# The last layer of a graph network: its gather and scatter phase replaced by a product with a dense count matrix

### Which function is being tuned?

```python
h = jnp.maximum(_layernorm(x), 0.0)
x = x + segment_sum(edge_weight[:, None] * h[src], dst) @ W0.T + b0     # first
h = jnp.maximum(_layernorm(x), 0.0)
for i in range(5):                                                      # convolutions
    W = (ssp(rbf @ fw1[i] + fb1[i]) @ fw2[i] + fb2[i]) * C[:, None]
    agg = segment_sum((h @ lin1_w[i])[src] * W, dst) / denom
    h = layernorm_affine(h + ssp(agg) @ lin2_w[i] + lin2_b[i])
x = x + h
h = jnp.maximum(_layernorm(x), 0.0)
alpha = jnp.tanh((h @ w_dst)[dst] + (h @ w_src)[src] + gate_b[0])       # gated
e = alpha * d[dst] * d[src] * edge_weight
x = x + segment_sum(h[src] * e[:, None], dst)
h = jnp.maximum(_layernorm(x), 0.0)
x = x + segment_sum(h[src], dst) @ W3.T + b3                            # last
```

### Which lines change?

The last stage sums the rows of `h` by edge with no weight, so its sum is a product of `h` with a matrix of edge counts, source by destination. The changed kernel builds that matrix (`adj`, 128 x 25 x 3,360 floats in HBM) and drops the gathers of the last phase.

In the first phase and the five convolutions it takes units of 256 edges: VectorE makes one-hot matrices of a unit (source lane, and source tile with the place among 20 destinations), TensorE multiplies them, and VectorE adds the 128 x 500 product to a slab in SBUF, which SyncE loads from `adj` and stores again after each 2 groups of edges. The first phase takes 6 slabs (48 units), each convolution 4 (32 units). `adj` is zeroed by five DMAs at the start. In the gated phase SyncE loads `adj` tile by tile, and TensorE multiplies each finished tile of `h` by 6 banks of 512 destinations, four such products behind the sums of each group; the remaining 53 columns, the last tile and the linear layer follow at the end. The semaphores that count gathers are set back after each phase.

```diff
+UNIT = 2 * P
+UNITS = GROUP // UNIT
+SPREAD = 20
+SLAB = 131
+SLAB_GROUPS = 2
+SLABS = GROUPS // SLAB_GROUPS
+SLAB_UNITS = SLAB_GROUPS * UNITS
+CELLS = TILES * SPREAD
+ADJ_W = 3360
+HI = 4096
+assert SLABS * SLAB_GROUPS == GROUPS and CELLS <= 512 and TILES * SLAB <= NPAD + WIN
+assert N_NODES <= ADJ_W - SLAB and SPREAD + N_NODES < HI
+FIRST_SLABS = 6
+CONV_SLABS = (SLABS - FIRST_SLABS) // DEPTH
+assert FIRST_SLABS + DEPTH * CONV_SLABS == SLABS
+SLAB_SLOTS = 6
+FIRST_SLOT_UNITS = (0, 0, 2, 2, 2, 2)
+CONV_SLOT_UNITS = (0, 2, 1, 2, 1, 2)
+assert sum(FIRST_SLOT_UNITS) == sum(CONV_SLOT_UNITS) == SLAB_UNITS
+FIRST_SLOT_AT = 14
+MAX_PASSES = -(-N_NODES // SPREAD) + 1
+BANK = 512
+BANKS = N_NODES // BANK
+REST = N_NODES - BANKS * BANK
+ADJ_RING = 3
+FILLS = 5
+DENSE_PER_GROUP = 4
...
+        def first_units(g):
+            s = g - FIRST_SLOT_AT
+            if not 0 <= s < FIRST_SLABS * SLAB_SLOTS:
+                return []
+            k, at = divmod(s, SLAB_SLOTS)
+            before = sum(FIRST_SLOT_UNITS[:at])
+            return [(k, before + n) for n in range(FIRST_SLOT_UNITS[at])]
+
+        def conv_units(g):
+            s = g // 2 - 1
+            if g % 2 or not 0 <= s < CONV_SLABS * SLAB_SLOTS:
+                return []
+            k, at = divmod(s, SLAB_SLOTS)
+            before = sum(CONV_SLOT_UNITS[:at])
+            return [(k, before + n) for n in range(CONV_SLOT_UNITS[at])]
+
+        FIRST_SLAB_LOAD = FIRST_SLOT_AT - 1
+        FIRST_SLAB_END = {FIRST_SLOT_AT + SLAB_SLOTS * (k + 1): k for k in range(FIRST_SLABS)}
+        CONV_SLAB_LOAD = 0
+        CONV_SLAB_END = {2 * SLAB_SLOTS * (k + 1) + 1: k for k in range(CONV_SLABS)}
+        assert max(*FIRST_SLAB_END, *CONV_SLAB_END) < GROUPS
+
+        dense_at = {}
+        at = 0
+        for b in range(MID):
+            for t in BLOCK_TILES[b]:
+                for n in range(BANKS):
+                    at = max(at, DENSE_PER_GROUP * (DONE_AT[b] + 2))
+                    dense_at.setdefault(min(at // DENSE_PER_GROUP, GROUPS), []).append((t, n))
+                    at += 1
+        dense_end = {t: g for g, items in dense_at.items() for t, n in items if n == BANKS - 1}
...
+                def load_slab(k):
+                    at = sp.value_load(origin[0:1, k:k + 1], min_val=0, max_val=ADJ_W - SLAB)
+                    sp.dma_start(slab[:, :, :], adj[:, :, bass.ds(at, SLAB)]).then_inc(slab_in, 16)
+                    return at
+
+                def store_slab(at):
+                    sp.wait_ge(slab_full, 1)
+                    sp.sem_inc(slab_full, -1)
+                    sp.dma_start(adj[:, :, bass.ds(at, SLAB)], slab[:, :, :]).then_inc(slab_out, 16)
+                    sp.wait_ge(slab_out, 16)
+                    sp.sem_inc(slab_out, -16)
...
+                            if g == load_at:
+                                if p == 0:
+                                    sp.wait_ge(adj_zeroed, 16 * FILLS)
+                                sp.wait_ge(slab_may_load, 1)
+                                sp.sem_inc(slab_may_load, -1)
+                                slab_at = load_slab(slabs[0])
+                            if g in end_at:
+                                k = end_at[g]
+                                store_slab(slab_at)
+                                if k + 1 < len(slabs):
+                                    slab_at = load_slab(slabs[k + 1])
+                                else:
+                                    sp.sem_inc(slabs_stored, 1)
...
+                def load_adj(t):
+                    for part, first, end in adj_tile[t % ADJ_RING]:
+                        sp.dma_start(part, adj[:, t, first * BANK:end * BANK]).then_inc(adj_in[t % ADJ_RING], 16)
+
+                def gated_phase(p):
+                    sp.wait_ge(buffers_free, 1)
+                    sp.sem_inc(buffers_free, -1)
+                    for part, ts in rest_parts:
+                        sp.dma_start(part[:, 0:len(ts) * REST].rearrange("p (t e) -> p t e", e=REST),
+                                     adj[:, ts[0]:ts[-1] + 1, BANKS * BANK:N_NODES]).then_inc(rest_in, 16)
+                    with sp.Fori(0, n_pass):
+                        for t in range(ADJ_RING):
+                            load_adj(t)
+                        t = ADJ_RING
+                        for g in range(GROUPS):
+                            relay(g)
+                            while t < TILES and dense_end.get(t - ADJ_RING, GROUPS) < g:
+                                adj_may_load()
+                                load_adj(t)
+                                t += 1
...
+                for n in range(FILLS):
+                    part = slice(n * TILES // FILLS, (n + 1) * TILES // FILLS)
+                    sp.dma_start(adj[:, part, :].rearrange("p t (r e) -> p (t r) e", e=480),
+                                 no_edges.unsqueeze(1).broadcast_to([P, TILES // FILLS * (ADJ_W // 480), 480]))\
+                      .then_inc(adj_zeroed, 16)
...
-                phase(DEPTH + 1, tables[DEPTH % 2], after_edges(2))
-                sp.sem_inc(table_ready, 1)
-                phase(DEPTH + 2, out, after_edges(1))
-
+                gated_phase(DEPTH + 1)
...
+                        pool.wait_ge(all_relayed, 1)
+                        pool.sem_inc(all_relayed, -1)
+                        pool.inc_swdge_sem(gathers, [halves_of(s) * HALF * 16 for s in range(RING)], mode="sub")\
+                            .then_inc(gathers_zero, 1)
+                        pool.inc_swdge_sem([gathers_last], [HALF * 16], mode="sub").then_inc(gathers_zero, 1)
 
                 for p in range(DEPTH + 1):
                     gather(tables[p % 2], D)
                 gather(table2, ROW2)
-                gather(tables[DEPTH % 2], D)
...
+                def unit_sums(units):
+                    for at in range(len(units)):
+                        pe.wait_ge(unit_ones, 1)
+                        pe.sem_inc(unit_ones, -1)
+                        for c in range(2):
+                            mm = pe.matmul(unit_ps[at], unit_lanes[2 * at + c], unit_cells[2 * at + c],
+                                           start=(c == 0), stop=(c == 1))
+                        mm.then_inc(unit_full, 1)
+
+                def units_taken(units):
+                    if units:
+                        pe.wait_ge(unit_taken, len(units))
+                        pe.sem_inc(unit_taken, -len(units))
+
+                def dense(items):
+                    for t, n in items:
+                        if n == 0:
+                            if BLOCK_TILES[t // 2][0] == t:
+                                pe.wait_ge(h_full, 1)
+                                pe.sem_inc(h_full, -1)
+                            loads = 16 * len(adj_tile[t % ADJ_RING])
+                            pe.wait_ge(adj_in[t % ADJ_RING], loads)
+                            pe.sem_inc(adj_in[t % ADJ_RING], -loads)
+                        mm = pe.matmul(dense_ps[n], y[:, t, :], adj_bank(t, n), start=(t == 0), stop=False)
+                        if n == BANKS - 1:
+                            mm.then_inc(adj_used, 1)
...
+                            dense(dense_at.get(g, []))
+                        dense([(t, n) for t in BLOCK_TILES[MID] for n in range(BANKS)])
+                        pe.wait_ge(rest_in, 16 * len(rest_parts))
+                        for t in range(TILES - 1):
+                            pe.matmul(rest_ps, y[:, t, :], adj_rest(t), start=(t == 0), stop=False)
+                        last_nodes()
...
+                    def last_tile(n):
+                        pe.matmul(dense_ps[n], y[:, t, :], adj_bank(t, n), start=False, stop=True).then_inc(dense_full, 1)
+
+                    def out_linear(b):
+                        pe.wait_ge(agg_full, 1)
+                        pe.sem_inc(agg_full, -1)
+                        if b == 1:
+                            pe.wait_ge(rest_taken, 1)
+                            pe.sem_inc(rest_taken, -1)
+                        if b > 1:
+                            pe.wait_ge(out_taken, 1)
+                            pe.sem_inc(out_taken, -1)
+                        for k, tile in enumerate(BLOCK_TILES[b]):
+                            mm = pe.matmul(out_ps[b % 2][:, k * P:(k + 1) * P], last_agg[:, TILE_AT[tile]:TILE_AT[tile] + P],
+                                           w3T[:, :], start=True, stop=True)
+                        mm.then_inc(lin_full, 1)
+
+                    pe.matmul(rest_ps, y[:, t, :], adj_rest(t), start=False, stop=True).then_inc(rest_full, 1)
+                    last_tile(0)
+                    last_tile(1)
+                    for n in range(2, BANKS):
+                        out_linear(2 * n - 4)
+                        last_tile(n)
+                        out_linear(2 * n - 3)
+                    for b in range(2 * BANKS - 4, BLOCKS):
+                        out_linear(b)
...
+                            unit_sums(conv_units(g + 1))
```

(154 more changed lines are left out.)

249 lines of the change are left out of this document (167 added, 82 removed).

### What does the profiler show before the change?

The page is one execution under the profiler, slowest core; times in us unless marked ns, Lnnn a source line. Parts: engine busy times, 40 slices in busy tenths (PEclk is TensorE's granted clock), DMA queues, the critical chain, the costliest instruction groups (busy, mean ns, idle before and its releaser), DMA issues. The chain is left out here.

```text
span 4392.0 us, 56303 instructions
## 1 busy us (share of the span) xinstructions
PE 2484.7 (57%) x13164; PEld 2218.7 (51%) x13164; DVE 2259.8 (51%) x7546; ACT 2152.2 (49%) x5584; POOL 3200.3 (73%) x3339
## 2 busy tenths in 40 slices
PE   2554556766566665666657666577763333333344
PEld 2544446656455654666546665466653333333333
DVE  3332256666666665666666666677763333322221
ACT  2444346665466555666556665566654455500000
POOL 5777767777677776777767777677775777767776
PEclk8555567777677776777667777667565555555555
DMA  6333222222222222222222221222211222212121
GB/s 131 102 100 99 77 66 67 70 72 58 67 69 70 68 58 67 69 71 68 58 69 66 71 71 54 70 69 68 70 52 42 57 58 57 57 49 56 55 56 53
DMA packets 193646, 297.44 MB, mean 68 GB/s; under 512 B 81669, under 2 KB 116194, under 8 KB 193302
## 3 DMA queue, kind: packets, MB, share of 16 engines
q0 software_dynamic: 106496, 219.17, 18.5%
q10 hardware_dynamic: 33974, 57.75, 4.6%
q1 hardware_dynamic: 52832, 16.73, 1.6%
HBM read 272.15 MB, written 21.27 MB: 67 GB/s over the span
## 5 line engine op out<-in xcount | busy, mean ns | idle before, releaser
L599 POOL DMA_INDIRECT rows<-table,staged_src x3328 | 3193.7, 960 | 1175.7 <-issue 892.3
L771 PE MATMUL pD<-scatter,msg 128*128 128x80 f32 x4160 | 753.3, 357 | 589.1 <-PEq L769 589.0
L771 PEld LDWEIGHTS pD<-scatter,msg 128*128 128x128 f32 x4160 | 713.2, 267 | 662.2 <-issue 662.1
L692 PE MATMUL pD<-scatter,rows 128*128 128x80 f32 x2496 | 573.3, 424 | 660.1 <-PEq L684 355.8
L763 PE MATMUL pC<-fw,hidden 128*128 (+1 forms) x4160 | 813.3, 371 | 234.6 <-PEq L761 233.3
L763 PEld LDWEIGHTS pC<-fw,hidden 128*128 128x128 f32 x4160 | 758.1, 279 | 271.3 <-issue 271.0
L692 PEld LDWEIGHTS pD<-scatter,rows 128*128 128x128 f32 x2496 | 545.8, 331 | 685.3 <-issue 685.3
L909 ACT ACTIVATE scatter<-onehot,c_e 128x80 f32<-128x80 bf16 x2080 | 549.5, 346 | 557.1 <-ACTq L907 557.1
L1132 DVE TENSOR_SCALAR onehot<-win,dst_rel 128x80 bf16<-128x80 f32 x2912 | 555.4, 284 | 32.2 <-DVEq L1061 32.1
L1349 DVE TENSOR_TENSOR msg<-msg,rows 128x512 f32<-128x512 f32 x520 | 336.8, 689 | 358.4 <-DVEq L1143 354.2
L1139 DVE COPY staged_src<-src_i 128x8 int32<-128x8 int32 x416 | 81.1, 195 | 748.8 <-DVEq L1151 748.8
(11 more groups left out here) (198 smaller groups left out, 1755.1 us busy)
## 6 DMA issues: line engine op xcount, KB each, us to landing
rows<-table,staged_src POOLq DMA_INDIRECT x3328, 2.5
basis<-basis_d ACTq DMA_DIRECT2D x130, 256.0 KB, 2.8
table<-node_rows SPq DMA_DIRECT2D x66, 128.0 KB, 1.8
msg<-in_edge_weight_dram ACTq DMA_DIRECT2D x54, 128.0 KB
basis_d<-basis ACTq DMA_DIRECT2D x26, 256.0 KB, 3.7
hidden<-in_edge_weight_dram ACTq DMA_DIRECT2D x48, 128.0 KB, 3.2
table<-node_rows SPq DMA_DIRECT2D x11, 132.0 KB, 2.5
out_dram<-node_rows SPq DMA_DIRECT2D x11, 128.0 KB, 1.8
```

Of the source, the lines that this page charges most:

```text
L599: pool.indirect_dma_start(out=rows[:, s, j, 0:width], out_offset=None, in_=tab[:, :], in_offset=bass.IndirectOffsetOnAxis(ap=staged_src[:, ...
L692: mm = pe.matmul(sum_ps, rows[:, g % RING, j, 0:D], scatter[:, g % 2, j, :], start=(j == 0), stop=(j == CH - 1))
L771: mm = pe.matmul(sum_ps, msg_of(g, h)[:, c * D:(c + 1) * D], scatter[:, g % 2, HALF * h + c, :], start=(h == 0 and c == 0), stop=(h == 1 a ...
```

### How fast was the old version?

| | |
|---|---|
| median of 3 runs | 4,408.0 us (4,405.46 to 4,411.02) |
| profiled execution, span from first to last instruction | 4,392.0 us |
| GpSimd (POOL) busy | 3,200.3 us, 73% of the span |
| VectorE (DVE) busy | 2,259.8 us, 51% |
| TensorE (PE) busy | 2,484.7 us, 57%, mean granted clock 0.634 |
| ScalarE (ACT) busy | 2,152.2 us, 49% |
| gathers | 3,328, mean 960 ns busy; GpSimd idle before them 1,175.7 us, of which 892.3 us "issue" |

### What did the forecast say?

The prediction took GpSimd's indirect gathers to pace every phase. From 4408 us it took off 494 for the dropped phase and added 105 for units, slower gathers, zeroing and preparation: 4019, predicted as 4020 us, range 3930 to 4130.

### What happened to the run time?

New time over old: 0.9285, so faster.

| | before | after |
|---|---|---|
| median of 4 runs | 4,407.4 us | 4,093.1 us (4,089.2 to 4,096.7) |
| ratio, 95% interval | | 0.9285 (0.9274 to 0.9296) |
| profiled execution, span | 4,392.0 us | 4,090.1 us |
| gathers | 3,328 | 2,912 |
| VectorE busy | 2,259.8 us | 2,547.0 us |

The change takes 314 us off. The timeline of GpSimd after the change shows the end of the first phase's stall, the first gather of each phase, and the last gather of all; behind them stands the last operation of the kernel. The bracket is the idle time before a gather and what ended it. These lines answer to the earlier trace rows.

What follows compares the result with a forecast made beforehand.

Steps and rivals of the forecast that it cites:

- The gain: End of the kernel: the last gather phase with its hand-over, 545 us, goes and a 50 us tail stays, about 494 us.
- a new tail: Behind the last gated gather: END block, about 15 us, then dense products and output blocks with stores, about 35 us.
- The other dense products: Gated phase: the dense products outside the tail were claimed to fit beside its gathers; no time charged.
- The cost: Whole kernel: 15 us for each of six phases, plus 15 us for zeroing and the longer preparation; 105 us.
- 15 us for units and slower gathers: First phase: the part of its 48 units' work that shows, together with slower gathers, charged at 15 us.
- 15 us for the zeros and the preparation: Zeroing 43 MB for the count matrix and the longer preparation, charged together at 15 us.
- a slack of 19%: Convolution phases: consumers have about 19% to spare, near 98 us in a phase of 530, from VectorE's waits for rows.
- 75 us for units and slower gathers: Five convolution phases: 32 units each make 96 us, as much as the slack; 15 us charged per phase.
- The price of a unit: Comparisons and addition for 256 edges: estimated 2 us busy and 3 us with its waits.
- Slower gathers: First and convolution phases: gathers slow down, included without a size of their own in the 15 us per phase.
- The forecast's way to a slower kernel: First and convolution phases: each unit stalls VectorE 6 us, 192 us against 98 us slack, ending near 4,480 us; slower 0.04.

### Why the forecast held, and which of its terms were off

**The main cause of the measured time** is the gather phase that is gone. All phases were paced by GpSimd, whose 416 gathers of 0.94 to 0.98 us, 0.30 us apart, fill 519 to 532 us of a phase. Behind the last gather of the gated phase there stood 545.6 us before and stand 48.0 us after: 497.6 us, of which 195.7 us are given back elsewhere. The runs show a fall of 314 us, the profiled executions one of 302 us.

**The gain was priced right, in part by luck.** The forecast took 545 us for the last phase with its hand-over, 50 us for a new tail, and 494 us for the difference (495 by these figures); 497.6 were measured. Inside the tail two errors of some 6 us cancel. A product with 512 columns was priced at 1.4 us, from a row at a granted clock of 0.71; the 12 of the last but one block of nodes (MID) run from 4055.96 to 4066.34 us in the timeline, 0.86 us each, 10.4 us instead of 17. What stands behind them took 23.8 us, where the forecast left 18.

```profile
4055.96 1.95 PE L921 MATMUL pA<-msg,y 128*128 128x512 f32 x4 [0.82 <-PEq L920]
...
4066.34 2.78 PE L1032 MATMUL pD<-fw,y 128*128 128x53 f32 x24
```

TensorE's granted clock was 0.98 in those last 48 us, the level of 2.4 GHz, with TensorE busy for 40 of them; in the gated phase before the change it was 0.51, the level of 1.2 GHz, with TensorE busy for 201 of 520 us.

**The other dense products fit beside the gathers**, as was forecast, but for 8 of 132, which ran beside the gated phase's last block: TensorE's busy time in the gated phase goes from 201 to 300 us and its granted clock from 0.51 to 0.67, and the gathers there take 525.1 us instead of 519.9.

**The cost was forecast too low: 105 us against 195.7.** The terms (with 1.2 us before the first gather and 5.2 us in the gated phase they make the 195.7):

1. *The first phase: 15 us for units and slower gathers, 15 us for the zeros and the preparation; measured 103.2 us.* This is the term that failed. The 43 MB of zeros that clear the count matrix were taken as traffic, and they were an obstacle in a queue. SyncE issues them ahead of its relays, by which it tells the other engines that gathered rows have landed, and stood 100 us in that issue; the first group was done at 163.6 us instead of 91.7. With the same zeros issued in 25 pieces between the relays, at 0.91 to 1.05 of the DMA engines' time, it was done at 99.9 us, and the first phase with its hand-over took 591.6 us instead of 640.0. The issues took SyncE 100 us in all either way. So 48 us of the cost are the place of the zeros, not their bytes.
2. *The slack of the first phase.* The forecast had read a slack of 19% in the convolutions and charged the first phase like them. A unit adds 256 edges to the count matrix. With the 48 units of the first phase left out, its consumers (VectorE, TensorE and ScalarE) took 9.2 us for a group, against 10.0 us of the gathers; with them, 10.55 us. The units cost 52 us there (640.0 to 587.8). Part of it looks like SyncE's queue again: SyncE waits for a slab's last addition and then for the landing of the slab's store before it relays on, and TensorE's waits for rows were 45.9 us with the units and 23.2 us without. No run moved these stores. Both edits together, the zeros between the relays and the 48 units left out, gave 94 us back.
3. *The convolutions: 75 us for units and slower gathers; measured 86.* The price of a unit was near: 2.2 us busy against 2. With the 160 units of the convolutions left out, their gathers took 2,657.3 us instead of 2,687.7 (before: 2,646.7), and the hand-over into the gated phase 43.3 us instead of 58.5. So the units' part is 45 us. Another 19 us is a step that the forecast did not have: the last slab of a phase is stored at group 49, and SyncE waits for its landing before it relays the rows of groups 50 and 51. With that store behind the last relay, the four hand-overs between convolutions took 74.9 us instead of 94.4. So it is luck that the sum of this term came near.
4. *Slower gathers* were forecast without a size. They are real: in these lines of GpSimd's timeline, while VectorE makes the comparisons of two units (1413.75 to 1416.2 us), two gathers take 1.06 and 1.01 us.

```profile
1411.73 0.94 POOL L851 DMA_INDIRECT rows<-table,staged_src  x1 [0.30 <-issue]
...
1414.27 1.06 POOL L851 DMA_INDIRECT rows<-table,staged_src  x1 [0.30 <-issue]
1415.63 1.01 POOL L851 DMA_INDIRECT rows<-table,staged_src  x1 [0.30 <-issue]
1416.95 0.95 POOL L851 DMA_INDIRECT rows<-table,staged_src  x1 [0.30 <-issue]
```

The Trainium skill, page "SBUF — State Buffer", section "SBUF: two separate sides", gives a mechanism: GpSimd writes the descriptors of such a DMA itself, and it is locked out of a port pair while VectorE runs an operation in a two-port mode. The runs agree in direction: without the units of the convolutions 30.3 of the 40.9 us came back. Whether the port is the reason, no run here shows.

**Why the total still lay in the range:** the removed phase is known from the trace to 1%, and it is nearly five times the cost that was guessed. An error of 90 us in the cost left 4,093 us within 3,930 to 4,130; that the range was wide enough for a queue which the forecast had not thought of is luck. The forecast's way to a slower kernel, a stall of 6 us for each unit, did not come: leaving units out gave back 52 us for 48 units of the first phase and 45 us for 160 of the convolutions, 1.1 and 0.3 us a unit.

**What stays open:** 9 us of the first phase (its slab stores were still there when both edits were made, and TensorE waited 28.0 us for rows), 10.6 us of the convolutions' gathers (their slab transfers were still there when the units were left out), 7 us of the hand-overs between them, 4 us of the one into the gated phase, and 5 us of the gated phase itself. Each of these stretches is read from one execution of a kernel, and such readings differ by several us where the code is the same: the first phase took 632.7 to 641.9 us in three kernels, the convolutions' gathers 2,679.6 to 2,688.3 us in four.

### What carries over to other kernels?

Where one engine's queue paces everything, count what the change adds to every in-order queue that passes on its results, and not only to the engines that calculate: the same 43 MB cost 48 us less when the queue that relays the gathers issued them in pieces between its relays. Read the slack of each phase from that phase: 19% in the convolutions said nothing of the first phase, whose consumers had 8% over the gathers. And when a phase is dropped whole and its work is moved, the gain can be read closely from the timeline (here to a per cent), while the price at the places where the work lands needs a row of each.

### What did the runs show of the hardware?

An issue can hold its queue: the five DMAs of 8.6 MB took 0.5 to 27 us each to issue (100 us together), at a busy share of the DMA engines of 1.04 to 1.05 from 50 to 150 us. Cut into 25 pieces of 1.7 MB they took 0.4 to 8.4 us each, and again 100 us together. A slab of 1.7 MB, issued by itself, took 0.6 us. The DMA engines moved 389 GB/s in all from 100 to 150 us, beside gathers that were hardly slowed: 0.96 us each on average until the ring was full, 0.95 us later in that phase.
